# Attention over a graph's edge scores on one core: square roots of a0 in the split, one seed product per batch, and the accumulators emptied by VectorE

## The chip, the cores and the metric

The kernel runs on one core of a Trainium2 chip. Time is device microseconds of one launch. The kernel before was timed in three runs: median 258.79 us, 258.1 to 259.46. Engines are TensorE (PE, with its weight loads PEld), VectorE (DVE), ScalarE (ACT), GpSimd (POOL) and SyncE (SP), which issues the DMAs.

## The reference, cut to what matters

```python
# x (8, 1024, 128) float32; adj (8, 1024, 1024) int32, here 0 or 1; a0..a3 (128,)
h = maximum(layernorm(x), 0)
e_k = leaky_relu(einsum('bid,bjd->bij', h * a_k, h), 0.2)       # k = 0..3
alpha = where(adj == 1, e0, -9e15); alpha = where(adj == 2, e1, alpha); ...  # 3: e2, 4: e3
out = x + matmul(softmax(alpha, axis=-1), h)
```

With adj of 0 and 1 only e0 counts. A row with no edge has equal weights for all columns, so its output is the mean of h. The main path relies on both; a guarded path (not run here) covers other data.

## The kernel before, in words

There are B = 8 batches of T = 8 row tiles of 128 rows. The scores of a batch are symmetric, so only their upper triangle is computed, as nine pieces of 512 columns.

**Scores.** `normalise` (ScalarE) makes h. `turn_h` (TensorE) transposes half a batch into a bank, `turn`. `round_hT` (ScalarE, L701) rounds it to fp32r, hT_hi, and multiplies that by a0, haT_hi. `split_hT` (VectorE, L820) computes the two remainders, hT_lo and haT_lo. `score` (TensorE, L534) makes three fp32r products for each part of a piece. `below_zero` (ScalarE) and `leaky_scores` (VectorE) apply the leaky ReLU and keep row maxima; from these comes one shift for the batch, and `exponential` (ScalarE) writes e_sb.

**Products.** The adjacency is packed to bytes by `pack` (GpSimd, some by ScalarE) and transposed by DMA into w_t. For a tile t, `right_part` (VectorE, L863) multiplies codes and e_sb for the columns from t on; for the others `turn_left` (TensorE, L552) transposes e_sb into `left` and `left_part` (VectorE, L873) multiplies. The two write pm. `aggregate` (TensorE) adds eight f32 blocks of 129 columns (128 of h and a column of ones, which gives the row sum) to the accumulators: three PSUM banks with 3, 3 and 2 tiles (`BANKS`). `look` (VectorE, L878) searches the codes for other values than 0 and 1.

**The seed.** Every accumulator of a batch begins with 2^-106 times the sum of h over all rows, which decides only rows without an edge. GpSimd sums h over the tiles (`halve_rows`, `sum_rows`, L415 to L427) into hs1, and `round_sum` (L429) splits hs1 into two fp32r parts. `add_seed` (TensorE, L567) multiplies the constant matrix `tiny` with both parts for each bank: six fp32r products of 390, 390 and 260 columns, waiting bank by bank for the eviction of the batch before.

**Emptying.** `evict` (ScalarE, L728) copies the three banks to agg_sb; `invert` (VectorE) takes reciprocals of the row sums; `scale` and `add_x` (GpSimd) finish the output. The last batch is finished by VectorE straight from PSUM. `statistics` (VectorE, L811) reads x two batches ahead, and `norm_factors` (GpSimd, L400) makes the factors from it.

**Order.** Each engine has its own list, written out by hand: a loop over steps s = 8 to 73, with c = s // 8 and r = s % 8 (called step r of batch c here). In step s TensorE makes the scores of batch c, the left transposes of tile s-9 and the blocks of tile s-10 (a tile later for the first batch, for which the lags are one less); in VectorE's list right and left products are of tile s-9. So in the steps from r = 2 on, the blocks are those of batch c-1, and batch c-2 is evicted at the start of ScalarE's step 2. The turning of the next batch's halves is in steps 4 and 5, rounding and split in 5 and 6, statistics in steps 1 and 2 (four tiles each). Every engine works its list in order; semaphores couple them. GpSimd waits for VectorE's right product of the step, in three steps for its look as well, before it starts its own work (L478 to L482).

## Time and profile before

| | |
|---|---|
| median of 3 runs | 258.79 us |
| profiled execution | 261.18 us, span 259.4 us |
| PE busy | 227.4 us (88%) |
| PEld busy | 209.4 us (81%) |
| DVE busy | 211.6 us (82%) |
| ACT busy | 153.4 us (59%) |
| POOL busy | 135.5 us (52%) |
| DMA queue of the kernel | 77.3% of 16 engines' span |
| mean granted TensorE clock | 0.966 |

Busy time counts overlapping instructions of one engine once. Matmuls are pipelined, so the time between two starts tells more of their cost than the duration of one. The granted clock is at its full level (2.4 GHz) nearly throughout; the page shows its lower level (1.2 GHz) around 26 to 39 us, before the first batch's blocks begin.

### The profile page before, as it was taken

To read this page: it belongs to the slowest core of one execution; us is meant where nothing else is said; L and a number is where in the kernel's file an instruction comes from. 1 tells how busy PE (TensorE), PEld (TensorE's weight loads), DVE (VectorE), ACT (ScalarE), POOL (GpSimd) and SP (SyncE) were. 2 spreads that over 40 slices of the span, in tenths; PEclk is the share of its full clock that TensorE was granted. 3 is DMA by queue.
4 is the path that set the end of the run, shared out by engine and by line. 5 is a ranking of instruction groups with operands and counts; after the bars stand their busy time and mean duration, and the time that the engine had idled before them with its cause. 6 is when DMAs were issued, how large, how long until landed. Compare 5 with 4: busy or idle time off the path is not lost.

```text
span 259.4 us, 5160 instructions
## 1 busy us (share of the span) xinstructions
PE 227.4 (88%) x1714; PEld 209.4 (81%) x1714; DVE 211.6 (82%) x531; ACT 153.4 (59%) x250; POOL 135.5 (52%) x186
## 2 busy tenths in 40 slices
PE   7785449999898999899989999899999999999960
PEld 7763239988787899788988899789988899999960
DVE  3758676978898889987998899889898789779771
ACT  1857853575885676875686587667685566162000
POOL 3589399116475556555747647555635374502500
PEclk9999558999999999999999999999999999999996
DMA  5999989999577649964999779994997472300211
GB/s 162 387 267 168 252 291 337 311 248 310 114 184 216 219 146 317 256 202 165 240 310 233 193 128 180 258 238 145 253 223 208 163 178 45 101 3 0 81 33 57
DMA packets 60813, 50.71 MB, mean 195 GB/s; under 512 B 36208, under 2 KB 52592, under 8 KB 60784
## 3 DMA queue, kind: packets, MB, share of 16 engines
q1 hardware_dynamic: 60784, 50.35, 77.3%
q8 instruction: 15, 0.25, 0.4%
q14 instruction: 14, 0.11, 0.2%
HBM read 37.75 MB, written 4.19 MB: 162 GB/s over the span
## 4 chain that ended last, share of the span: by engine, by line
PE 48%; DVE 28%; DMA 8%; issue 7%; ACT 3%; SPq 2%; POOL 2%; DVEq 0%
PE acc L584 26%; PE scores L547 10%; PE left L563 8%; DVE e_sb L835 7%; DMA adj_sb<-in_adj 6%; DVE pm L876 5%; DVE pm L871 5%; DVE odd L882 3%; DVE stats L813 3%; ACT below L715 2%; DMA w_t<-w 2%; PE acc L578 2%; PE turn L521 2%; DVE hT_lo L823 2%; POOL w L398 2%
## 5 line engine op out<-in xcount | busy, mean ns | idle before, releaser
L584 PE MATMUL acc<-h_sb,pm 128*128 128x129 f32 x1024 | 125.6, 276 | 1.6 <-DVE pm L876 1.3
L584 PEld LDWEIGHTS acc<-h_sb,pm 128*128 128x128 f32 x1024 | 119.8, 192 | 4.0 <-issue 4.0
L715 ACT ACTIVATE below<-scores 128x512 f32<-128x512 f32 x68 | 40.5, 597 | 60.1 <-PE scores L547 58.6
L398 POOL TENSOR_SCALAR w<-adj_sb 128x1024 int8<-128x1024 uint32 x44 | 45.9, 1047 | 45.3 <-DVE pm L871 35.3
L835 DVE CUSTOM_DVE_ANT_0 e_sb<-scores,below 128x512 f32<-128x512 f32 x68 | 46.4, 685 | 24.6 <-ACT below L715 24.4
L871 DVE TENSOR_TENSOR pm<-w_t,e_sb 128x1024 f32<-128x1024 int8 (+3 forms) x64 | 56.6, 886 | 3.4 <-ACT e_sb L720 1.7
L720 ACT ACTIVATE e_sb<-e_sb,neg_shift 128x1024 f32<-128x1024 f32 (+1 forms) x40 | 42.0, 1057 | 10.7 <-DVE neg_shift L853 10.7
L547 PE MATMUL scores<-hT_hi,haT_lo 128*128 128x512 f32 (+3 forms) x90 | 36.5, 406 | 8.8 <-DVE row_max L835 4.9
L876 DVE TENSOR_TENSOR pm<-w_t,left 128x128 f32<-128x128 int8 (+6 forms) x56 | 38.1, 681 | 2.7 <-PE left L563 2.5
L563 PE MATMUL left<-ident,e_sb 128*128 128x128 f32 x224 | 34.3, 276 | 6.6 <-DVE pm L876 6.4
L563 PEld LDWEIGHTS left<-ident,e_sb 128*128 128x128 f32 x224 | 26.1, 141 | 13.9 <-issue 11.4
L444 POOL TENSOR_TENSOR o_sb<-agg_sb,inv 128x512 f32<-128x512 f32 x14 | 16.8, 1202 | 32.0 <-DVE pm L871 23.4
L698 ACT ACTIVATE h_sb<-x_sb,shift,rstd 128x128 f32<-128x128 f32 x64 | 27.5, 484 | 9.0 <-POOL shift L413 9.0
L547 PE MATMUL scores<-hT_hi,haT_hi 128*128 128x512 f32 (+3 forms) x90 | 32.0, 356 | 0.0
L547 PE MATMUL scores<-hT_lo,haT_hi 128*128 128x512 f32 (+3 forms) x90 | 31.8, 353 | 0.0
L547 PEld LDWEIGHTS scores<-hT_hi,haT_lo 128*128 128x128 f32 x90 | 17.4, 194 | 11.1 <-issue 5.9
L882 DVE SCALAR_TENSOR_TENSOR odd<-w_t,odd 128x512 int32<-128x512 int32 x32 | 25.3, 790 | 0.3
L726 ACT CAST w<-adj_sb 128x1024 int8<-128x1024 uint32 x20 | 20.7, 1037 | 0.0
L547 PEld LDWEIGHTS scores<-hT_hi,haT_hi 128*128 128x128 f32 x90 | 17.4, 193 | 2.1
L450 POOL TENSOR_TENSOR o_sb<-o_sb,x_sb 128x512 f32<-128x512 f32 x14 | 18.1, 1297 | 0.5 <-DVE pm L871 0.5
L813 DVE BATCH_NORM_STATS2 stats<-x_sb 128x6 f32<-128x128 f32 x64 | 13.8, 277 | 5.3 <-DMA x_sb<-in_x 5.3
L547 PEld LDWEIGHTS scores<-hT_lo,haT_hi 128*128 128x128 f32 x90 | 17.6, 196 | 0.3
(81 smaller groups left out, 220.4 us busy)
## 6 DMA issues: line engine op xcount, KB each, us to landing
adj_sb<-in_adj SPq DMA_DIRECT2D x32, 1024.0 KB, 6.0
x_sb<-in_x SPq DMA_DIRECT2D x7, 512.0 KB, 5.5
out<-o_sb SPq DMA_DIRECT2D x7, 512.0 KB, 3.2
w_t<-w SPq DMA_TRANSPOSE x64, 5.3
x_sb<-in_x SPq DMA_DIRECT2D x2, 256.0 KB, 3.2
out<-o_sb SPq DMA_DIRECT2D x2, 192.0 KB, 2.0
out<-o_sb SPq DMA_DIRECT2D x1, 128.0 KB, 1.8
a_col<-in_L_gnn_a SPq DMA_DIRECT2D x4, 0.5 KB, 6.2
```

The lines of the kernel that those rows point to most:

```text
L398: eng.tensor_scalar(codes_of, adj_of, 1.0, 0.0, ALU.mult, ALU.add).then_inc(packed, 1)
L547: ins = eng.matmul(bank[:, at:at + hi - lo], lhs[:, c % 2, rows], rhs[:, c % 2, cols], start=(n == 0), stop=(n == 2))
L563: ins = eng.transpose(left[:, i * P:(i + 1) * P], e_tile(b * T + i)[:, (t - i) * P:(t - i + 1) * P], ident[:, :])
L584: return eng.matmul(acc_block(i), pm[:, n % PS, i * P:(i + 1) * P], h_sb[:, n // T % HS, n % T, 0:D + 1], start=False, stop=(n % T == T - ...
L698: nc.scalar.activation(h_sb[:, c % HS, t, 0:D], x_sb[:, c % XS, t], ACT.Relu, bias=shift[:, c % 2, t:t + 1], scale=rstd[:, c % 2, t:t + 1] ...
L715: nc.scalar.activation(below[:, i % RS], score_bank(i), ACT.Relu, scale=SLOPE - 1.0).then_inc(below_ready, 1)
L720: nc.scalar.activation(e_sb[:, b % 3, lo:hi], e_sb[:, b % 3, lo:hi], ACT.Exp, bias=neg_shift[:, b:b + 1]).then_inc(e_ready, 1)
L813: eng.bn_stats(stats[:, t], x_sb[:, c % XS, t]).then_inc(stats_ready, 1)
L835: eng.tensor_tensor_reduce(e_piece(i), score_bank(i), below[:, i % RS], 1.0, -3.0e38, ALU.add, ALU.max, row_max[:, b % 2, k:k + 1]).then_i ...
L871: eng.tensor_tensor(pm[:, n % PS, t * P:N], codes(n)[:, t * P:N], e_tile(n), ALU.mult).then_inc(right_done, 1)
L876: eng.tensor_tensor(pm[:, n % PS, 0:t * P], codes(n)[:, 0:t * P], left[:, 0:t * P], ALU.mult).then_inc(left_done, 1)
L882: eng.scalar_tensor_tensor(odd[:, :], w_t[:, b % 2, u].bitcast(I32), OTHER_BITS, odd[:, :], op0=ALU.bitwise_and, op1=ALU.bitwise_or).then_ ...
```

## The change

Scores use the square root of |a0| on both sides: hT_hi is the rounded product of the turned tile and root_a, hT_lo its remainder (one VectorE operation instead of two), and haT_hi and haT_lo are these times the sign of a0 (`round_hT` and the new `sign_lo`, both ScalarE). GpSimd computes the root by a power, VectorE the sign, ahead of the first batch; a0's wait moves ahead of VectorE's statistics of batch 1.

The seed of a batch is one f32 product of 129 columns into `turn` (`sum_seed`, in step 0), copied to `seed` by ScalarE (`keep_seed`). The first block of each bank starts the bank itself. VectorE empties the banks in `evict`, adding `seed` while it does so; it does this at the start of its step 2, and ScalarE's copies go. The last batch is seeded in its banks, by three f32 products (`seed_banks`), once all three evictions of the batch before are done. `round_sum` goes. The statistics of step 2 move, two tiles to step 3 and two to step 5.

```diff
-        hs1 = sb("hs1", [P, W])
-        hs_hi = sb("hs_hi", [P, W], F32R)
-        hs_lo = sb("hs_lo", [P, W], F32R)
+        hs1 = sb("hs1", [P, 2, D + 1])
+        seed = sb("seed", [P, D + 1])
...
-                    eng.tensor_tensor(hs1[:, 0:D + 1], hs4[:, 0], hs4[:, 1], ALU.add).then_inc(summed, 1)
-                def round_sum(c):
-                    eng.wait_ge(summed, c + 1)
-                    if c:
-                        eng.wait_ge(seeded, c)
-                    eng.tensor_copy(hs_hi[:, :], hs1[:, :]).then_inc(rounded, 1)
-                    eng.wait_ge(rounded, 2 * c + 1)
-                    eng.tensor_tensor(hs_lo[:, :], hs1[:, :], hs_hi[:, :].bitcast(F32), ALU.subtract).then_inc(rounded, 1)
+                    if c >= 2:
+                        eng.wait_ge(seed_ready, c - 1)
+                    eng.tensor_tensor(hs1[:, c % 2], hs4[:, 0], hs4[:, 1], ALU.add).then_inc(summed, 1)
...
+                eng.wait_ge(abs_ready, 1)
+                eng.tensor_tensor(root_a[:, :], abs_a[:, :], half_col[:, :], ALU.pow).then_inc(root_ready, 1)
...
-                        eng.wait_ge(lo_ready, half + 1)
+                        eng.wait_ge(split, half + 1)
                     elif c:
-                        eng.wait_ge(lo_ready, 2 * c + half)
+                        eng.wait_ge(split, 2 * c + half)
+                        if c >= 3:
+                            eng.wait_ge(seed_kept, c - 2)
...
-                def add_seed(b):
-                    eng.wait_ge(rounded, 2 * b + 2)
+                def seed_banks(b):
+                    eng.wait_ge(summed, b + 1)
+                    eng.wait_ge(evicted, len(BANKS) * b)
                     for k, tiles in enumerate(BANKS):
+                        n = len(tiles)
+                        ins = eng.matmul(acc_rows(k, n), tiny[:, :], hs1[:, b % 2].unsqueeze(1).to_broadcast([P, n, D + 1]),
+                                         start=True, stop=False, skip_group_check=True)
+                    ins.then_inc(seed_ready, 1)
+                def sum_seed(b):
+                    eng.wait_ge(summed, b + 1)
+                    eng.wait_ge(split, 2 * min(b + 2, B))
+                    eng.matmul(turn[:, 0:D + 1], tiny[:, :], hs1[:, b % 2], start=True, stop=True).then_inc(seed_ready, 1)
+                def add_block(n, i):
+                    first = n % T == 0 and n // T < B - 1
+                    return eng.matmul(acc_block(i), pm[:, n % PS, i * P:(i + 1) * P], h_sb[:, n // T % HS, n % T, 0:D + 1],
+                                      start=first and i % PER_BANK == 0, stop=(n % T == T - 1), skip_group_check=True)
+                def await_bank(n, i):
+                    if n % T == 0 and i % PER_BANK == 0:
+                        b = n // T
                         if b:
-                            eng.wait_ge(evicted, 3 * (b - 1) + k + 1)
-                        else:
-                            eng.wait_ge(lo_ready, 4)
+                            eng.wait_ge(evicted, len(BANKS) * (b - 1) + i // PER_BANK + 1)
+                        elif i == 0:
+                            eng.wait_ge(split, 4)
...
+                        await_bank(n, i)
...
+                        sum_seed(c - 2)
                     n = at_step(s, LAG)
                     if n is not None:
-                        if n % T == 0:
-                            add_seed(n // T)
+                        if n == G - T:
+                            seed_banks(B - 1)
...
-                    nc.scalar.copy(hT_hi[:, c % 2, cols], bank).then_inc(hi_ready, 1)
+                    nc.scalar.activation(hT_hi[:, c % 2, cols], bank, ACT.Copy, scale=root_a[:, 0:1]).then_inc(hi_ready, 1)
                     eng.wait_ge(hi_ready, c * 4 + 2 * half + 1)
                     nc.scalar.activation(haT_hi[:, c % 2, cols], hT_hi[:, c % 2, cols].bitcast(F32), ACT.Copy,
-                                         scale=a_col[:, 0:1]).then_inc(hi_ready, 1)
+                                         scale=sign_a[:, 0:1]).then_inc(hi_ready, 1)
+                def sign_lo(c, half):
+                    cols = slice(half * HALF, (half + 1) * HALF)
+                    eng.wait_ge(split, c * 2 + half + 1)
+                    nc.scalar.activation(haT_lo[:, c % 2, cols], hT_lo[:, c % 2, cols].bitcast(F32), ACT.Copy,
+                                         scale=sign_a[:, 0:1]).then_inc(lo_ready, 1)
...
-                def evict(b):
+                def keep_seed(b):
+                    eng.wait_ge(seed_ready, b + 1)
                     if b:
-                        eng.wait_ge(scaled, 2 * b)
-                    for k, tiles in enumerate(BANKS):
-                        if k < 2:
-                            eng.wait_ge(acc_ready, 2 * b + k + 1)
-                        else:
-                            eng.wait_ge(agg_done, (b + 1) * T)
-                        n = len(tiles)
-                        nc.scalar.copy(agg_sb[:, tiles[0]:tiles[0] + n, 0:D + 1], acc_rows(k, n)).then_inc(evicted, 1)
+                        eng.wait_ge(evicted, len(BANKS) * b)
+                    nc.scalar.copy(seed[:, :], turn[:, 0:D + 1]).then_inc(seed_kept, 1)
...
+                for half in range(2):
+                    sign_lo(0, half)
...
-                    if r == 2 and 0 <= c - 2 < B - 1:
-                        evict(c - 2)
...
+                    if r in (6, 7) and c + 1 < B:
+                        sign_lo(c + 1, r - 6)
...
+                    if r == 0 and 2 <= c <= B:
+                        keep_seed(c - 2)
...
-                    eng.tensor_tensor(hT_lo[:, c % 2, cols], bank, hT_hi[:, c % 2, cols].bitcast(F32), ALU.subtract)
-                    eng.wait_ge(hi_ready, c * 4 + 2 * half + 2)
-                    eng.scalar_tensor_tensor(haT_lo[:, c % 2, cols], bank, a_col[:, 0:1], haT_hi[:, c % 2, cols].bitcast(F32),
-                                             op0=ALU.mult, op1=ALU.subtract).then_inc(lo_ready, 1)
+                    eng.scalar_tensor_tensor(hT_lo[:, c % 2, cols], bank, root_a[:, 0:1], hT_hi[:, c % 2, cols].bitcast(F32),
+                                             op0=ALU.mult, op1=ALU.subtract).then_inc(split, 1)
...
+                def evict(b):
+                    eng.wait_ge(seed_kept, b + 1)
+                    if b:
+                        eng.wait_ge(scaled, 2 * b)
+                    for k, tiles in enumerate(BANKS):
+                        if k < 2:
+                            eng.wait_ge(acc_ready, 2 * b + k + 1)
+                        else:
+                            eng.wait_ge(agg_done, (b + 1) * T)
+                        n = len(tiles)
+                        eng.tensor_tensor(agg_sb[:, tiles[0]:tiles[0] + n, 0:D + 1], acc_rows(k, n),
+                                          seed[:, :].unsqueeze(1).to_broadcast([P, n, D + 1]), ALU.add).then_inc(evicted, 1)
...
+                eng.tensor_scalar(sign_a[:, :], a_col[:, 0:1], 0.0, 2.0, ALU.is_ge, ALU.mult).then_inc(sign_ready, 1)
+                eng.wait_ge(sign_ready, 1)
+                eng.tensor_scalar(sign_a[:, :], sign_a[:, :], -1.0, None, ALU.add).then_inc(sign_ready, 1)
...
+                    if r == 2 and 0 <= c - 2 < B - 1:
+                        evict(c - 2)
...
-                    if r == 2 and c + 2 < B:
-                        statistics(c + 2, range(HT, T))
+                    if r == 3 and c + 2 < B:
+                        statistics(c + 2, range(HT, HT + 2))
+                    if r == 5 and c + 2 < B:
+                        statistics(c + 2, range(HT + 2, T))
```

## Rows read from the trace of the kernel before

**Rows 1.** Windows: each engine's busy us (instructions) in two batches.

```profile
110.20:138.20 28.00, 26.70 (x207) 24.67 (x208) 25.22 (x64) 19.58 (x32) 16.58 (x23) 1.00 0.83 225
...
194.20:222.20 28.00, 27.39 (x216) 25.48 (x215) 23.49 (x47) 15.87 (x23) 14.25 (x15) 1.00 0.54 143
```

**Rows 2.** The chain of waits in order of time, 110 to 147: start, us, what.

```profile
110.20 0.63 PE turn L521 x4
...
135.74 0.63 PE left L563 x4
...
138.22 0.63 PE turn L521 x4
...
142.27 0.82 DVE pm L876
...
144.07 1.79 PE acc L584 x16
145.86 1.38 PE scores L547 x6
```

**Rows 3.** Timeline of VectorE, 110 to 139: start, us, engine, line, operation.

```profile
119.31 0.69 DVE L835 CUSTOM_DVE_ANT_0 e_sb<-scores,below 128x512 f32<-128x512 f32 x1 [0.99 <-ACT below L715]
...
124.13 0.87 DVE L813 BATCH_NORM_STATS2 stats<-x_sb 128x6 f32<-128x128 f32 x4
...
125.33 1.63 DVE L871 TENSOR_TENSOR pm<-w_t,e_sb 128x896 f32<-128x896 int8 x1
...
132.27 2.25 DVE L882 SCALAR_TENSOR_TENSOR odd<-w_t,odd 128x512 int32<-128x512 int32 x2
...
136.72 0.69 DVE L823 TENSOR_TENSOR hT_lo<-turn,hT_hi 128x512 fp32r<-128x512 f32 x1
137.33 0.74 DVE L825 SCALAR_TENSOR_TENSOR haT_lo<-turn,a_col,haT_hi 128x512 fp32r<-128x512 f32 x1
```

**Rows 4.** Timeline of GpSimd, 110 to 139.

```profile
124.70 1.30 POOL L421 TENSOR_TENSOR hs<-h_sb 128x516 f32<-128x516 f32 x1
...
131.64 1.61 POOL L444 TENSOR_TENSOR o_sb<-agg_sb,inv 128x512 f32<-128x512 f32 x1
136.37 1.04 POOL L444 TENSOR_TENSOR o_sb<-agg_sb,inv 128x512 f32<-128x512 f32 x1 [3.12 <-DVE pm L871]
```

**Rows 5.** Timeline of TensorE, 110 to 139.

```profile
115.21 0.84 PE L563 MATMUL left<-ident,e_sb 128*128 128x128 f32 x6 [0.49 <-DVE pm L876]
...
122.62 2.02 PE L584 MATMUL acc<-h_sb,pm 128*128 128x129 f32 x16
...
126.39 1.95 PE L584 MATMUL acc<-h_sb,pm 128*128 128x129 f32 x16
```

**Rows 6.** Groups by form, the whole span: count, busy us, mean ns, idle before.

```profile
L707 ACT ACTIVATE haT_hi<-hT_hi,a_col 128x512 fp32r<-128x512 f32 x16 | 11.6, 723 | 0.5
L871 DVE TENSOR_TENSOR pm<-w_t,e_sb 128x896 f32<-128x896 int8 x8 | 11.4, 1431 | 0.1
L825 DVE SCALAR_TENSOR_TENSOR haT_lo<-turn,a_col,haT_hi 128x512 fp32r<-128x512 f32 x14 | 10.5, 748 | 0.1
...
L876 DVE TENSOR_TENSOR pm<-w_t,left 128x384 f32<-128x384 int8 x8 | 4.4, 549 | 0.0
```

**Rows 7.** The chain of waits at the first batch's seed and at the last one's.

```profile
38.05 1.73 PE acc L578 x6
...
232.09 0.97 PE acc L578 x6
```

**Rows 8.** Timeline of ScalarE: the first mask, and the last evictions.

```profile
16.05 1.06 ACT L715 ACTIVATE below<-scores 128x512 f32<-128x512 f32 x2
...
230.96 1.44 ACT L737 COPY agg_sb<-acc 128x387 f32<-128x387 f32 x3
```

**Rows 9.** Timeline of TensorE: the first scores, and a turning of batch 7.

```profile
13.33 0.40 PE L547 MATMUL scores<-hT_hi,haT_hi 128*128 128x512 f32 x1
...
193.82 0.63 PE L521 MATMUL turn<-ident,h_sb 128*128 128x128 f32 x4 [0.57 <-DVE haT_lo L825]
```

More of the change, by code:

```diff
@@ L116, in build @@
         ident = sb("ident", [P, P])
-        tiny = sb("tiny", [P, P], F32R)
+        tiny = sb("tiny", [P, P])
         neg_half = sb("neg_half", [P, T])
@@ L126, in build @@
         h_sb = sb("h_sb", [P, HS, T, W])
+        half_col = sb("half_col", [P, 1])
+        root_a = sb("root_a", [P, 1])
+        sign_a = sb("sign_a", [P, 1])
         hT_hi = sb("hT_hi", [P, 2, N], F32R)
@@ L197, in build @@
         abs_ready = sem("abs_ready")
+        sign_ready = sem("sign_ready")
+        root_ready = sem("root_ready")
+        split = sem("split")
         wide_ready = sem("wide_ready")
@@ L220, in build @@
         summed = sem("summed")
-        rounded = sem("rounded")
-        seeded = sem("seeded")
+        seed_ready = sem("seed_ready")
+        seed_kept = sem("seed_kept")
         inv_ready = sem("inv_ready")
@@ L453, in _ @@
                 eng.memset(neg_half[:, :], -0.5).then_inc(zeroed, 1)
-                eng.wait_ge(zeroed, 2)
+                eng.memset(half_col[:, :], 0.5).then_inc(zeroed, 1)
+                eng.wait_ge(zeroed, 3)
                 eng.affine_select(out=ident[:, :], in_=ident[:, :], compare_op=ALU.not_equal, fill=1.0,
@@ L470, in _ @@
                 sum_rows(0)
-                round_sum(0)
                 pack(T)
@@ L501, in _ @@
                         sum_rows(c)
-                        round_sum(c)
                 eng.wait_ge(flag_ready, 1)
@@ L545, in score @@
                         cols = slice(t * P + lo, t * P + hi)
-                        for n, (lhs, rhs) in enumerate(((haT_lo, hT_hi), (haT_hi, hT_lo), (haT_hi, hT_hi))):
+                        for n, (lhs, rhs) in enumerate(((haT_hi, hT_lo), (haT_lo, hT_hi), (haT_hi, hT_hi))):
                             ins = eng.matmul(bank[:, at:at + hi - lo], lhs[:, c % 2, rows], rhs[:, c % 2, cols],
@@ L575, in add_seed @@
                             eng.wait_ge(leaky_ready, PIECES)
-                        n = len(tiles)
-                        for part, sums in enumerate((hs_lo, hs_hi)):
-                            ins = eng.matmul(acc[:, k, 0:n * W], tiny[:, :], sums[:, :].unsqueeze(1).to_broadcast([P, n, W]),
-                                             start=(part == 0), stop=False, skip_group_check=True)
-                    ins.then_inc(seeded, 1)
-                def add_block(n, i):
-                    return eng.matmul(acc_block(i), pm[:, n % PS, i * P:(i + 1) * P], h_sb[:, n // T % HS, n % T, 0:D + 1],
-                                      start=False, stop=(n % T == T - 1), skip_group_check=True)
@@ L750, in _ @@
                     round_hT(1, half, FIRST_TURN[half])
+                for half in range(2):
+                    sign_lo(1, half)
                 for s in range(T, LAST):
                     c, r = s // T, s % T
-                    if r == 2 and 0 <= c - 2 < B - 1:
-                        evict(c - 2)
                     chunk = r + (c == 1)
@@ L935, in _ @@
                     statistics(0, range(half * HT, (half + 1) * HT))
-                eng.wait_ge(x_loaded[1], 16)
-                for half in range(2):
-                    statistics(1, range(half * HT, (half + 1) * HT))
                 eng.memset(odd[:, :], 0).then_inc(odd_ready, 1)
@@ L942, in _ @@
                                          op0=ALU.mult, op1=ALU.max).then_inc(abs_ready, 1)
+                eng.tensor_scalar(sign_a[:, :], a_col[:, 0:1], 0.0, 2.0, ALU.is_ge, ALU.mult).then_inc(sign_ready, 1)
+                eng.wait_ge(sign_ready, 1)
+                eng.tensor_scalar(sign_a[:, :], sign_a[:, :], -1.0, None, ALU.add).then_inc(sign_ready, 1)
                 eng.wait_ge(abs_ready, 1)
                 eng.tensor_copy(wide[:, :], abs_a[:, 0:1].to_broadcast([P, P])).then_inc(wide_ready, 1)
+                eng.wait_ge(x_loaded[1], 16)
+                for half in range(2):
+                    statistics(1, range(half * HT, (half + 1) * HT))
                 for half in range(2):
```

7 lines of the change are left out of this document (3 added, 4 removed).

## The prediction

> **What bounds the kernel now.** I read the page's busy shares first: no engine is full, but TensorE and VectorE are both above 80%, so neither share alone says which one sets the time. The second view is the engines' work by batch. The middle batches take 28.0 us each; in the one from 110.2 us TensorE is busy 26.7 us and VectorE 25.2 us, and in the last full one VectorE is down to 23.5 us (its statistics are over) while TensorE is at 27.4 us [rows 1]. So the bound changes hands inside a batch, and the third view, the chain of waits, says where. Take one mark that comes once a batch: the turning of the next batch's second half starts at 110.20 and again at 138.22, 28.02 us later [rows 2]. Between them lies one long stretch on VectorE, which from 119.31 on runs without a gap worth naming until its left product of tile 3, and TensorE waits for that one at 135.74 [rows 2, 3]. After that the chain is TensorE's, except at 142.27, where TensorE again waits for a left product; VectorE makes it late because the split of a half (0.69 and 0.74 us, shown for the half before) stands ahead of it [rows 2, 3]. The fourth view is VectorE beside GpSimd: the right product of tile 1, 128x896, takes 1.63 us here and 1.43 in the mean, although a product of its size reading the turned tile would take about 1.1 us (0.55 us at 384 columns [rows 6], plus 512 at 1.1 ns a column, the slope from there to 0.69 us at 512 [rows 3]). It started at 125.33, while GpSimd's halving of the rows ran from 124.70 for 1.30 us; the two looks from 132.27 on take 2.25 us and meet GpSimd's scaling (131.64, 1.61 us) in the same way [rows 3, 4].
>
> **The change, part by part, in one middle batch.** Times are those of the profiled run; I move its rows.
>
> *The split.* hT_lo becomes one fused operation, and haT_lo moves to ScalarE as a sign. VectorE loses the 0.69 us operation, 0.61 us in start-to-start spacing (136.72 to 137.33), for each half and keeps one of 0.75 us [rows 3, 6]. The first half's lies behind the critical left product of tile 3; it helps the left product of tile 4, which isn't late. The second half's stands ahead of the left product at 142.27: that comes 0.61 us sooner, TensorE is idle 0.49 us before the same place in the batch before [rows 5], its last scores' end a modelled one, and the chain moves by **-0.6**. The cover for ScalarE's added work, two operations of 0.72 us a batch [rows 6] less three evictions, is the slack until the next batch's first scores: the second sign can start when the second split is done (142.27-0.61, about 141.7) and TensorE wants it at its scores, 145.86-0.6 = 145.3 [rows 2], 3.6 us for one mask, one sign and possibly a pack. Without that cover up to 0.7 us a batch would come back. If the pointer scale lengthens hT_hi, it is to 0.72 us at most, the row of haT_hi; nothing waits for it alone.
>
> *The eviction on VectorE.* Three operations on 128x387, 387 and 258 with one operand in PSUM. No such row exists; the nearest is the left product (PSUM and SBUF, 128x384: 0.55 us [rows 6]), so 0.48+0.48+0.34 = **+1.3** in spacing. Lower bound: ScalarE's loss is a gain nowhere, so not below 1.2. Upper bound: the fused form at 512 columns, 0.75 us each, 2.25. I take 1.3, the same shape and port. It stands in the VectorE stretch, right behind step 1's statistics. Its wait for TensorE's last blocks is met: they end about 1.8 us after 122.62, at 124.4, and VectorE arrives at 125.33 (both move alike) [rows 3, 5]. Queued behind it are right product 1, leaky, left product 1: everything of steps 2 to 4.
>
> *The statistics.* Four tiles of step 2 (1.2 us, from 124.13 to 125.33 for the four of step 1 [rows 3]) leave the stretch; two come back in step 3 (+0.6); the other two go behind left product 4 in step 5, where VectorE stands idle for over 1 us. **-0.6** in the stretch.
>
> *GpSimd's halving.* It now runs beside statistics and eviction, and right product 1 starts after it: of its 1.63 us about 0.7 goes. The two statistics of step 3 run beside the scaling, so products and looks of step 4 meet about 0.6 us of it instead of 1.1: **-0.7 to -1.2** together, I take **-0.9**; 0 if the eviction itself is held up. What the row shows is that the product ended at 126.96, one uncontended product after the halving's end. The Trainium skill, SBUF - State Buffer, Who interferes with whom, has it as an exclusive lock between GpSimd and a VectorE instruction with two SBUF inputs, and none with at most one; by it the eviction, whose other input is in PSUM, isn't held. If it were held as the product is, the sum would be 0.65 us a batch worse. The rows of the split agree: beside GpSimd's scaling it took its usual 0.69 us (136.72 beside 136.37 [rows 3, 4]).
>
> *The seed.* Six products (0.97 us on the chain in the last batch [rows 7], **-1.0** on TensorE, their last ending at 126.39, where the blocks begin [rows 5]) become one 128x129 product, 0.22 us (a block's share of eight in 1.79 us [rows 2]), in step 0. TensorE isn't the last comer in steps 2 to 4, so this gives nothing in a middle batch by itself, but it makes room: the first block now waits for bank 0 on VectorE (about 0.5 us) and still starts earlier than 126.39. In step 0 the 0.22 us lie behind what VectorE waits for. GpSimd loses its rounding: off the path.
>
> Sum of a middle batch: -0.6 +1.3 -0.6 -0.9 = -0.8, and the first split's 0.61 us no longer makes the turning wait for VectorE; as I move the rows, the second turning stands 1.0 us earlier. I take **-1.0**, for the batches of c = 2 to 5: **-4.0**.
>
> *First batch (c = 1).* The seeds take 1.73 us on the chain, at the lower clock [rows 7]. They go; the first blocks then run in part at the lower clock, so -1.1 there, and -0.6 at the turning, which waits for haT_lo: **-1.7** (bounds -0.8 and -2.3).
>
> *Prologue.* Root and sign need a0 and a GpSimd power (1 us) that fits before the first pack; ScalarE's sequence (two more operations of 0.72 us ahead of the first sign) puts the first scores about 1.3 us later. But the first mask starts at 16.05, behind a normalisation, with scores ready by 13.33+0.40 [rows 8, 9]: covered, and right product 0 waits for the transposed codes anyway. **0** (up to +1).
>
> *Batch c = 6*, without statistics: TensorE is last nearly throughout, and at 193.82 waits 0.57 us for haT_lo [rows 9]. Seeds -1.0 held back by VectorE in steps 2 to 4, splits -0.6 twice: **-1.6** (bounds -0.7, -2.2). *c = 7*: no turning, **-0.9** (0, -1.2).
>
> *Last batch.* Its banks are seeded by three full f32 products of 387, 387 and 258 columns: at the blocks' 1.72 ns a column 1.78 us, against 0.97 on the chain now [rows 7]: +0.8. They wait for all three evictions; ScalarE's now run from 230.96 [rows 8], beside the blocks, and VectorE's last ends about 0.6 us after TensorE is ready: +0.6. One summing product in an idle-free stretch: +0.3. **+1.7** (bounds +0.8, +2.3).
>
> Sum: -1.7 -4.0 -1.6 -0.9 +1.7 = **-6.5 us**: 261.18 (span 259.4 and 1.8 around it) becomes 254.7. The profiled run was 0.9% above the median of 258.79, so the same 2.5% gives **252.4 us**.
>
> **Rivals.** (A) *The eviction fills what the statistics freed.* GpSimd's operations are released by VectorE's products, so they move with them, and collide elsewhere: the -0.9 goes. For it: GpSimd's idle time in the table ends mostly at products. Against: the halving is released by right product 0, ahead of the eviction. Middle batches then give -0.2 each, c = 6 -1.0, c = 7 -0.3: -0.8 -1.7 -1.3 +1.7 = -2.1, 256.7 us.
> (B) *VectorE becomes the bound and holds the accumulators.* Place: step 2, where TensorE's first block of the new batch waits for bank 0 and left product 1 comes 1.3 to 2.25 us later. At 0.75 us an operation, held up by the halving too, a middle batch costs 0.95+0.75 more than forecast, +0.7: +2.8, c = 1 -1.7, c = 6 and 7 -0.1, tail +2.3: +3.3, 262.1 us, slower. It decides from about 1.9 us of eviction a batch with the product still held, or 2.6 without. For it: VectorE has no gap in that stretch. Against: the 0.55 us row.
> (C) *The signs are late.* ScalarE reaches the second sign behind mask and pack, the first scores of a batch wait: +0.7 on six batches, -2.3 in all, 256.5 us. Against: 3.6 us of slack.
> (D) *More than forecast*: every collision avoided and c = 6 at its bound: -9, 249.9 us.
>
> **How the numbers follow.** Forecast 0.60, A 0.16, B 0.09, C 0.05, D 0.10. The forecast's own range from its bounds is 250.5 to 255.5. A measurement tells 0.5% (1.3 us) from no change. Faster: forecast, D, and most of A and C, 0.83. Same: the rest of A and C and the mild end of B, 0.08. Slower: 0.09. The range takes in A, C and D's middle and leaves out B and the ends: 249.6 to 257.3.
>
> **What would show it.** Turnings about 27.0 us apart in the middle; evictions of 0.55, 0.55 and 0.42 us; the 128x896 product near 1.0 us; no wait of TensorE before the left transposes of step 7; the first block of a batch waiting up to 0.5 us for an eviction; at the end three seeding products of 0.6 us. Evictions above 0.7 us, or a product of 1.6 us still beside the halving, would prove it wrong; so would scores that wait for the sign of haT_lo.

## The result, and the profile after

The changed kernel takes 257.98 us in the median of 20 runs (255.59 to 261.05), the kernel before 259.41 us in 20 runs beside it; the ratio is 0.9941, 95% interval 0.9916 to 0.9965. A second set of the same kernel gave 0.9964 (0.9928 to 0.9999). So it is faster by about half a per cent, 1.5 us, where 6.4 were forecast, and the time lies 0.7 us above the range. The profiled execution took 256.39 us (span 254.6). The ratios here and below compare runs in the chip's faster state alone and are not the quotients of the medians beside them.

The busy times of the page fell on TensorE and stood still on VectorE:

```profile
PE 220.7 (87%) x1686; PEld 203.9 (80%) x1686; DVE 211.2 (83%) x538; ACT 157.8 (62%) x252; POOL 136.6 (54%) x171
```

The windows of the same two batches, moved to their marks (columns as in [rows 1]; the last three numbers are the granted clock as a share of 2.4 GHz, the DMA's share and GB/s), say it by stage: TensorE has 1.0 us less to do in the middle batch, VectorE 0.3 us more.

```profile
106.25:134.25 28.00, 25.71 (x205) 23.86 (x204) 25.48 (x65) 20.03 (x32) 17.27 (x21) 1.00 0.89 226
190.00:218.00 28.00, 26.88 (x217) 25.23 (x216) 24.04 (x51) 16.33 (x23) 13.92 (x13) 1.00 0.53 141
```

The mark of the prediction, the start of the second turning of a batch, cuts both profiled executions into stages. c = 2 took 27.65 us before and 27.68 after; below, "a middle batch" is one of c = 3 to 5, which repeat within 0.02 us in most runs (late_scale: 26.66, 26.50, 26.48).

| stage, us | before | after | change | forecast |
|---|---|---|---|---|
| start to right product 0 of the first batch | 33.07 | 29.36 | -3.7 | 0 |
| from there to the first mark (c = 1) | 21.46 | 21.15 | -0.3 | -1.7 |
| a middle batch (110.20 to 138.22 and 106.25 to 134.30) | 28.02 | 28.05 | +0.03 | -1.0 |
| c = 6 | 27.59 | 26.17 | -1.4 | -1.6 |
| c = 7, mark to the seven left transposes | 33.17 | 32.59 | -0.6 | -0.9 |
| the last batch, seven left transposes to seven | 19.07 | 20.40 | +1.3 | +1.7 |

The -3.7 is no part of the change: in the second set's profile the same kernel reached that product at 32.91, and the ten other kernels tried below reached it at 29.4 to 32.6. It goes with when the first transfers land: the product waits 1.30 us for the transposed codes in the kernel before and 1.65 in the second set's profile, and not at all in this one. Without the -3.7 the two profiled spans differ by 1.1 us, near the 1.5 of the medians. Nearly all that is missing is in the batches c = 2 to 5, 4 x 1.0 us.

**One middle batch in three pieces.** Between two marks: turning to VectorE's mask product at the head of its long stretch (L857), 9.11 us before and 8.47 after; from there to TensorE's four left transposes, 16.43 and 17.33; from there to the next turning, 2.48 and 2.25. The first and the third piece gave what was forecast (-0.6 and -0.2). The second grew by 0.90 where it should have shrunk by 0.2. This is its timeline on VectorE after (start, us; lines answer to [rows 3]: L857 to L835, L893 to L871, L904 to L882):

```profile
114.72 0.69 DVE L857 CUSTOM_DVE_ANT_0 e_sb<-scores,below 128x512 f32<-128x512 f32 x1 [1.04 <-ACT below L737]
...
119.54 0.87 DVE L837 BATCH_NORM_STATS2 stats<-x_sb 128x6 f32<-128x128 f32 x4
...
120.74 1.32 DVE L917 TENSOR_TENSOR agg_sb<-acc,seed 128x387 f32<-128x387 f32 x3
121.98 1.08 DVE L893 TENSOR_TENSOR pm<-w_t,e_sb 128x896 f32<-128x896 int8 x1
...
123.90 1.09 DVE L893 TENSOR_TENSOR pm<-w_t,e_sb 128x768 f32<-128x768 int8 x1
124.92 0.68 DVE L904 SCALAR_TENSOR_TENSOR odd<-w_t,odd 128x512 int32<-128x512 int32 x1
...
127.14 0.79 DVE L893 TENSOR_TENSOR pm<-w_t,e_sb 128x640 f32<-128x640 int8 x1
127.85 2.98 DVE L904 SCALAR_TENSOR_TENSOR odd<-w_t,odd 128x512 int32<-128x512 int32 x2
130.75 0.68 DVE L857 CUSTOM_DVE_ANT_0 e_sb<-scores,below 128x512 f32<-128x512 f32 x1
```

Taking each operation from its start to the start of the next one, the evictions add 1.24, the statistics take 0.52 away, the 128x896 product loses 0.55 (1.08 beside 1.63), the two others change by +0.20 and -0.22, and the two looks add 0.73 (2.90 against 2.17): +0.9. Now GpSimd in the same stretch, which [rows 4] showed before:

```profile
120.11 1.29 POOL L427 TENSOR_TENSOR hs<-h_sb 128x516 f32<-128x516 f32 x1
123.15 1.05 POOL L404 TENSOR_SCALAR w<-adj_sb 128x1024 int8<-128x1024 uint32 x1 [1.75 <-DVE pm L893]
124.16 0.90 POOL L414 TENSOR_SCALAR neg_mean<-mv 128x4 f32<-128x4 f32 x1
125.14 0.52 POOL L415 TENSOR_SCALAR var_eps<-mv 128x4 f32<-128x4 f32 x1
125.74 1.02 POOL L417 TENSOR_TENSOR rstd<-var_eps,neg_half 128x4 f32<-128x4 f32 x1
...
127.12 1.72 POOL L404 TENSOR_SCALAR w<-adj_sb 128x1024 int8<-128x1024 uint32 x1
128.81 1.47 POOL L443 TENSOR_TENSOR o_sb<-agg_sb,inv 128x512 f32<-128x512 f32 x1
```

The halving (120.11) now lies beside statistics and eviction, and the product after it is short, as forecast. But the first two operations on the factors, 128x4 each and 0.20 and 0.19 us before, take 0.90 and 0.52: the first ends at 125.06, just behind the 128x768 product (124.99), the second at 125.66, just behind the look (125.60). The next pack therefore starts at 127.12, long after the look of step 3 that it used to wait for; it takes 1.72 us instead of 1.05 beside the 128x640 product and runs into the first look of step 4, and the scaling meets the second. The two looks take 1.42 and 1.53 us, where the look of step 3 takes 0.68. The chain of waits (start, us, what) names a line but not the cause: after the looks' line it has 1.30 us of "issue", time in which VectorE waited for nothing that the profile shows, and the rest of GpSimd's scaling (to 130.28) lies in it.

```profile
127.93 1.46 DVE odd L904
129.45 1.30 issue
130.75 0.68 DVE e_sb L857
```

On TensorE the wait before six left transposes [rows 5] is gone, and the one before four, 0.73 us in the kernel before, is 1.86; the first block of a batch waits 0.42 us for the eviction; no wait for splits is left at the turning of batch 7 [rows 9]; and at the end three full f32 seeds (x6, two records each) follow an eviction.

```profile
110.62 0.84 PE L565 MATMUL left<-ident,e_sb 128*128 128x128 f32 x6
...
121.41 2.02 PE L588 MATMUL acc<-h_sb,pm 128*128 128x129 f32 x16 [0.42 <-DVE agg_sb L917]
...
132.05 0.63 PE L565 MATMUL left<-ident,e_sb 128*128 128x128 f32 x4 [1.86 <-DVE pm L898]
...
188.52 0.60 PE L523 MATMUL turn<-ident,h_sb 128*128 128x128 f32 x4
...
226.79 1.97 PE L575 MATMUL acc<-hs,tiny 128*128 128x387 f32 x6 [0.58 <-DVE agg_sb L917]
228.61 1.95 PE L588 MATMUL acc<-h_sb,pm 128*128 128x129 f32 x16
```

The groups by form that answer to [rows 6] have the sizes of the split and the eviction as they were forecast, and the sign beside them:

```profile
L917 DVE TENSOR_TENSOR agg_sb<-acc,seed 128x387 f32<-128x387 f32 x14 | 7.0, 545 | 0.0
L917 DVE TENSOR_TENSOR agg_sb<-acc,seed 128x258 f32<-128x258 f32 x7 | 2.9, 415 | 0.0
...
L847 DVE SCALAR_TENSOR_TENSOR hT_lo<-turn,root_a,hT_hi 128x512 fp32r<-128x512 f32 x14 | 10.4, 746 | 3.4 <-ACT hT_hi L721 3.4
L721 ACT ACTIVATE hT_hi<-turn,root_a 128x512 fp32r<-128x512 f32 x14 | 9.5, 680 | 0.0
L729 ACT ACTIVATE haT_lo<-hT_lo,sign_a 128x512 fp32r<-128x512 f32 x16 | 11.2, 709 | 0.0
```

### The profile page after: what moved, and what is told of

It is laid out like the page before. It is cut to its first block, busy times and chain, and to the rows that moved or that the text cites. A ratio compares the mean times of both kernels' runs of the same rounds, so it can differ in the third digit from the quotient of the medians.

```text
span 254.6 us, 5115 instructions
## 1 busy us (share of the span) xinstructions
PE 220.7 (87%) x1686; PEld 203.9 (80%) x1686; DVE 211.2 (83%) x538; ACT 157.8 (62%) x252; POOL 136.6 (54%) x171
## 4 chain that ended last, share of the span: by engine, by line
PE 41%; DVE 39%; issue 10%; ACT 6%; POOL 1%; DMA 1%; DVEq 0%; ACTq 0%
PE acc L588 21%; PE left L565 8%; PE scores L549 8%; DVE pm L893 8%; DVE e_sb L857 8%; DVE odd L904 6%; DVE pm L898 5%; DVE agg_sb L917 3%; DVE stats L837 3%; ACT below L737 2%; ACT e_sb L742 1%; DVE mv L842 1%; PE turn L523 1%; DMA x_sb<-in_x 1%; ACT h_sb L715 1%
## 5 line engine op out<-in xcount | busy, mean ns | idle before, releaser
L404 POOL TENSOR_SCALAR w<-adj_sb 128x1024 int8<-128x1024 uint32 x44 | 50.3, 1150 | 46.8 <-DVE pm L893 41.3
L857 DVE CUSTOM_DVE_ANT_0 e_sb<-scores,below 128x512 f32<-128x512 f32 x68 | 46.5, 684 | 20.0 <-ACT below L737 19.9
L893 DVE TENSOR_TENSOR pm<-w_t,e_sb 128x1024 f32<-128x1024 int8 (+3 forms) x64 | 52.0, 813 | 0.9 <-ACT e_sb L742 0.8
L549 PE MATMUL scores<-hT_lo,haT_hi 128*128 128x512 f32 (+3 forms) x90 | 36.4, 404 | 6.1 <-ACT haT_lo L729 5.3
L443 POOL TENSOR_TENSOR o_sb<-agg_sb,inv 128x512 f32<-128x512 f32 x14 | 17.4, 1245 | 29.3 <-DVE pm L893 19.6
L549 PE MATMUL scores<-hT_hi,haT_lo 128*128 128x512 f32 (+3 forms) x90 | 31.9, 354 | 0.0
L904 DVE SCALAR_TENSOR_TENSOR odd<-w_t,odd 128x512 int32<-128x512 int32 x32 | 31.5, 986 | 0.3
```

Of the source, the lines that this page charges most:

```text
L404: eng.tensor_scalar(codes_of, adj_of, 1.0, 0.0, ALU.mult, ALU.add).then_inc(packed, 1)
L549: ins = eng.matmul(bank[:, at:at + hi - lo], lhs[:, c % 2, rows], rhs[:, c % 2, cols], start=(n == 0), stop=(n == 2))
L857: eng.tensor_tensor_reduce(e_piece(i), score_bank(i), below[:, i % RS], 1.0, -3.0e38, ALU.add, ALU.max, row_max[:, b % 2, k:k + 1]).then_i ...
L893: eng.tensor_tensor(pm[:, n % PS, t * P:N], codes(n)[:, t * P:N], e_tile(n), ALU.mult).then_inc(right_done, 1)
L904: eng.scalar_tensor_tensor(odd[:, :], w_t[:, b % 2, u].bitcast(I32), OTHER_BITS, odd[:, :], op0=ALU.bitwise_and, op1=ALU.bitwise_or).then_ ...
```

## The experiments

The theory: GpSimd's operations and VectorE's products and looks, which read two SBUF operands, keep each other waiting; the statistics, which read one, were the cover under which GpSimd's factors passed, and the change took that cover away. The rival: VectorE is simply full, with 1.3 us of eviction in a stretch that had no gap, and its order matters little. All ratios are to the kernel before, which was run beside each. Each kernel has 4 to 12 runs; where the intervals of two ratios overlap, the totals do not tell two variants apart, and the stages of the profiled executions, one for each kernel, have to speak. A diff is against the changed kernel unless it says otherwise.

**again**: the changed kernel once more.

> The changed kernel itself once more, to see what of its profiled 256.4 us is the start. Theory (collisions eat the middle): turnings again 28.0 to 28.1 us apart in the middle and the time within 255.6 to 259.4, near 0.994 of before; the start until the first right product may differ by some us between two profiles. Rival (the profile was a lucky one in its middle): turnings other than 28.05 apart.

Measured: 259.06 us, ratio 0.9964 (0.9928 to 0.9999). The gain is real and small. Middle batches 28.05 to 28.06 us again; the stretch up to the first right product is what moved.

**late_scale**: GpSimd's first scaling and the next batch's first factors go to step 4.

```diff
-                        if r == 3:
+                        if r == 4:
                             scale(b, 0)
-                    if r == 2 and c + 2 < B:
+                    if r == 4 and c + 2 < B:
                         norm_factors(c + 2, 0, mv_ready, moments_ready, rstd_ready, shift_ready)
```

> The changed kernel, with GpSimd's first scaling and the factors of batch c+2's first half moved from steps 3 and 2 to step 4, behind the two looks. Theory (the middle's gain went into GpSimd's operations that meet VectorE's products and looks): the two looks of step 4 take 1.4 us instead of 2.98, turnings come 26.5 to 27.0 us apart instead of 28.05, about -5 us in all, ratio to before near 0.975. Rival (VectorE is the bound through its own eviction, collisions are only where its slack shows): turnings stay above 27.7 and the ratio stays at 0.99 or above.

Measured: 251.7 us, ratio 0.963 (0.9556 to 0.9703). Turnings come about 26.5 us apart (c = 4 and 5: 26.49), 1.56 less, with not one operation less on any engine. The looks of step 4 on VectorE are back at their own length, and TensorE's wait is nearly gone:

```profile
127.07 0.79 DVE L893 TENSOR_TENSOR pm<-w_t,e_sb 128x640 f32<-128x640 int8 x1
127.78 1.41 DVE L904 SCALAR_TENSOR_TENSOR odd<-w_t,odd 128x512 int32<-128x512 int32 x2
```

```profile
130.41 0.63 PE L565 MATMUL left<-ident,e_sb 128*128 128x128 f32 x4 [0.31 <-DVE pm L898]
```

A full VectorE could not have given this. The collisions that these two moves avoid cost 1.5 us a middle batch.

**stats_back**: the statistics return to step 2, eviction and split stay.

```diff
-                    if r == 3 and c + 2 < B:
-                        statistics(c + 2, range(HT, HT + 2))
-                    if r == 5 and c + 2 < B:
-                        statistics(c + 2, range(HT + 2, T))
+                    if r == 2 and c + 2 < B:
+                        statistics(c + 2, range(HT, T))
```

> The changed kernel with the statistics of before, all four tiles of the second half in step 2. Theory (GpSimd's factors and its pack ran beside these statistics, and lost that cover when they moved): the two looks of step 4 and the right products of 768 and 640 columns lose less than they do now, and the middle batches get longer by no more than 0.3 us, ratio 0.990 to 0.998. Rival (moving the statistics gave the stretch 0.6 us, as forecast): each of four middle batches gets 0.6 to 1.2 us longer, ratio 1.003 to 1.01.

Measured: 256.42 us, ratio 0.988 (0.9822 to 0.9939); 27.85 us a middle batch. 0.6 us more work in the stretch, and yet 0.2 us less a batch than the changed kernel. GpSimd shows why: beside the four statistics (123.07 to 124.3) the factors take 0.20 us again, the pack 1.05. (The last line is VectorE's.)

```profile
122.43 1.05 POOL L404 TENSOR_SCALAR w<-adj_sb 128x1024 int8<-128x1024 uint32 x1 [1.75 <-DVE pm L893]
123.44 0.20 POOL L414 TENSOR_SCALAR neg_mean<-mv 128x4 f32<-128x4 f32 x1
123.72 0.19 POOL L415 TENSOR_SCALAR var_eps<-mv 128x4 f32<-128x4 f32 x1
123.99 1.02 POOL L417 TENSOR_TENSOR rstd<-var_eps,neg_half 128x4 f32<-128x4 f32 x1
...
126.02 1.05 POOL L404 TENSOR_SCALAR w<-adj_sb 128x1024 int8<-128x1024 uint32 x1 [0.69 <-DVE odd L904]
127.03 1.60 POOL L443 TENSOR_TENSOR o_sb<-agg_sb,inv 128x512 f32<-128x512 f32 x1
...
124.36 0.91 DVE L893 TENSOR_TENSOR pm<-w_t,e_sb 128x768 f32<-128x768 int8 x1
```

One pair of these rows does not fit the theory: the power (rstd, 123.99, 1.02 us) overlaps the 128x768 product (124.36, 0.91 us) for 0.65 us, and both keep the time that they have elsewhere. The kernel before has the same (128.61, 1.03 us, beside 128.97, 0.91 us). The other way round the power is held: behind a 128x640 product that starts 0.01 us ahead of it, it takes 1.69 us (before_spread, 43.69). So in the middle batches it was the two small operations ahead of the power that needed the cover; why a running power holds no product was not tried.

**before_spread**: the other way round, the kernel before with this one edit (the same lines, signs exchanged).

> The kernel before with one edit: four tiles of statistics leave step 2, two go to step 3 and two to step 5. Theory (statistics, which read one SBUF operand, are the cover under which GpSimd's small operations and its halving pass): GpSimd's two factor operations of 128x4 grow from 0.2 us to 0.5 to 0.9 us, the pack and the scaling behind them start later and meet the products and looks of step 4, looks of a pair grow from 2.2 toward 3 us; of the 0.6 us that leaves the stretch ahead of step 4 at most 0.2 us is seen, so turnings stay 27.8 to 28.1 us apart and the ratio is 0.995 to 1.002. Rival (the spreading is worth its 0.6 us, and only the eviction disturbs GpSimd): turnings 27.4 us apart, ratio 0.985 to 0.99.

Measured: 260.45 us, ratio 1.0049 (1.0012 to 1.0087), turnings 28.42 us apart instead of 28.02. The spreading alone makes the kernel slower, with no eviction on VectorE at all: the factors grow exactly as in the changed kernel. The theory had allowed 28.1 at most, so it had the sign and not the size; and it had the looks of step 4 grow toward 3 us, where they stay at 2.25 and the 128x640 product grows instead, from 1.00 us to 1.42.

```profile
127.89 0.90 POOL L408 TENSOR_SCALAR neg_mean<-mv 128x4 f32<-128x4 f32 x1
128.87 0.52 POOL L409 TENSOR_SCALAR var_eps<-mv 128x4 f32<-128x4 f32 x1
...
131.16 1.42 DVE L871 TENSOR_TENSOR pm<-w_t,e_sb 128x640 f32<-128x640 int8 x1
```

The same two small operations in the kernel before:

```profile
128.05 0.20 POOL L408 TENSOR_SCALAR neg_mean<-mv 128x4 f32<-128x4 f32 x1
128.33 0.19 POOL L409 TENSOR_SCALAR var_eps<-mv 128x4 f32<-128x4 f32 x1
```

**late_norm**: of late_scale's two edits only the second, the factors.

> The changed kernel with only the factors of batch c+2's first half moved from GpSimd's step 2 to step 4; the first scaling stays in step 3. Theory (these factors, waiting behind two-input products, push pack and scaling into the looks): pack starts behind the look of step 3 without a wait, the scaling then meets the right product of 640 columns for 0.6 us instead of the looks, middle batches 27.0 to 27.4 us, ratio 0.975 to 0.983. Rival (the scaling alone is what the looks meet, wherever the factors are): looks still above 2.2 us for two, middle batches 27.7 or more, ratio 0.987 or above.

Measured: 253.81 us, ratio 0.9767 (0.971 to 0.9825); 27.03 us a middle batch. The scaling then runs at 126.47 for 1.04 us, the 128x640 product at 126.85 is held to 1.34, and the looks are free (1.41): of 1.56 us the factors alone are worth 1.02, the scaling 0.54.

```profile
126.85 1.34 DVE L893 TENSOR_TENSOR pm<-w_t,e_sb 128x640 f32<-128x640 int8 x1
128.11 1.41 DVE L904 SCALAR_TENSOR_TENSOR odd<-w_t,odd 128x512 int32<-128x512 int32 x2
```

With the factors out of the way, and nothing else changed, the middle batch has the length that was forecast for it (27.0).

**before_late_scale**: both GpSimd edits in the kernel before.

> The kernel before, with the same two moves on GpSimd (scaling and factors to step 4), nothing of the change. Theory (the change is worth what was forecast once GpSimd's work stands out of its way): middle batches 27.0 to 27.5 us, since the right product of 896 columns still meets the halving, ratio to before 0.983 to 0.99, so the change is worth 2 to 2.5% on top (late_scale was at 0.963). Rival (nearly all of late_scale's gain is the move's and the change itself is worth little in any order): ratio 0.965 to 0.975.

Measured: 257.26 us, ratio 0.9905 (0.9872 to 0.9939); 27.61 us a middle batch (27.0 to 27.5 had been expected), the 128x896 product still 1.62 beside the halving. Against it late_scale is at 0.963/0.9905 = 0.972 (the two intervals together leave about 0.01 either way), and its middle batches are 1.12 us shorter. In an order in which GpSimd keeps out of the way, the change is worth 2.8%, about the 2.5% that was forecast for it in the order as it stands.

**late_stats_back**: late_scale with the statistics back in step 2.

> The changed kernel with both GpSimd moves (next batch's first factors and the first scaling in step 4) and the statistics back in step 2 as before. Theory: once no GpSimd work stands in steps 2 and 3, the statistics cover nothing, and the spreading is worth what was forecast for it: turnings 26.5 + 0.5 = about 27.0 us apart, 2 to 3 us slower than with the spread statistics (251.7 us), ratio about 0.973. Rival (VectorE's order does not matter any more, because TensorE is the later one in steps 2 to 4 once the collisions are gone): turnings 26.5 us apart and ratio 0.963 again.

Measured: 252.7 us, ratio 0.972 (0.9621 to 0.9819), 27.02 to 27.04 us a middle batch against 26.49. So the spreading is worth its 0.5 us once GpSimd's factors are elsewhere; beside them it costs 0.2 (stats_back) or 0.4 (before_spread).

**act_evict**: ScalarE empties the banks again at its step 2, VectorE not; the batch's seed is left out of what it writes, so rows without an edge come out otherwise. The diff shows the two operations only; the loop around them and its waits move too.

```diff
-                        eng.tensor_tensor(agg_sb[:, tiles[0]:tiles[0] + n, 0:D + 1], acc_rows(k, n),
-                                          seed[:, :].unsqueeze(1).to_broadcast([P, n, D + 1]), ALU.add).then_inc(evicted, 1)
...
+                        nc.scalar.activation(agg_sb[:, tiles[0]:tiles[0] + n, 0:D + 1], acc_rows(k, n), ACT.Relu,
+                                             bias=tiny[:, 0:1]).then_inc(evicted, 1)
```

> The changed kernel with ScalarE emptying the banks at the start of its step 2; it adds the constant 2^-106 instead of the batch's seed (the seed product and its copy still run), so rows without an edge come out otherwise. It leaves the eviction's 1.24 us a batch out of VectorE. Theory (eviction costs what was forecast, and its length decides when GpSimd's work meets VectorE's): middle batches 0.8 to 1.8 us shorter than 28.05, ratio near 0.975. Rival (VectorE isn't the one that ends last): less than 0.4 us a batch, ratio above 0.988.

Measured: 254.0 us, ratio 0.9772 (0.9701 to 0.9843), 27.34 us a middle batch. 1.24 us of VectorE's work goes, and the middle batch is 0.71 shorter and no more, because the eviction had kept the halving and the 128x896 product apart; here they meet again (1.61 us instead of 1.08), and the looks are as long as in the changed kernel:

```profile
119.68 1.61 DVE L907 TENSOR_TENSOR pm<-w_t,e_sb 128x896 f32<-128x896 int8 x1
...
126.09 2.97 DVE L918 SCALAR_TENSOR_TENSOR odd<-w_t,odd 128x512 int32<-128x512 int32 x2
```

**old_split**: the two VectorE operations of the old split, no root and no sign. The diff shows VectorE's part; ScalarE's sign of haT_lo goes, and the waits for `split` become waits for `lo_ready`.

```diff
-                    eng.scalar_tensor_tensor(hT_lo[:, c % 2, cols], bank, root_a[:, 0:1], hT_hi[:, c % 2, cols].bitcast(F32),
-                                             op0=ALU.mult, op1=ALU.subtract).then_inc(split, 1)
+                    eng.tensor_tensor(hT_lo[:, c % 2, cols], bank, hT_hi[:, c % 2, cols].bitcast(F32), ALU.subtract)
+                    eng.wait_ge(hi_ready, c * 4 + 2 * half + 2)
+                    eng.scalar_tensor_tensor(haT_lo[:, c % 2, cols], bank, a_col[:, 0:1], haT_hi[:, c % 2, cols].bitcast(F32),
+                                             op0=ALU.mult, op1=ALU.subtract).then_inc(lo_ready, 1)
```

> The changed kernel with the split of before: two VectorE operations for each half, no root, no sign; the seed, the eviction on VectorE and the spread statistics stay. Theory (the split did what the forecast said, and the order's collisions ate another term): turnings of middle batches about 28.6 us apart instead of 28.05 (VectorE's second operation of the second half stands ahead of the left product of step 7 again, and TensorE waits before the left x6 again), batch c = 6 about 27.2 instead of 26.17; in all 4 to 5 us slower than the changed kernel, ratio to before about 1.01. Rival (the split's saving had no worth on the path, since VectorE's later stretch sets the pace anyway): turnings still 28.05 apart, ratio 0.995, the time of the changed kernel.

Measured: 263.65 us, ratio 1.016 (1.0105 to 1.0216); turnings 28.87 us apart (+0.82), c = 6 26.99 (+0.82). The split is worth 0.8 us a batch and about 2% in all; what the rest of the change brings in this order is a loss. TensorE's wait before the six transposes is back beside the longer one:

```profile
116.38 0.84 PE L565 MATMUL left<-ident,e_sb 128*128 128x128 f32 x6 [0.51 <-DVE pm L888]
...
137.82 0.63 PE L565 MATMUL left<-ident,e_sb 128*128 128x128 f32 x4 [1.86 <-DVE pm L888]
```

**late_seed**: the last batch's seeds are added behind its last transposes, onto banks that its first blocks have begun, and wait for no eviction.

```diff
-                    eng.wait_ge(evicted, len(BANKS) * b)
...
-                                         start=True, stop=False, skip_group_check=True)
+                                         start=False, stop=False, skip_group_check=True)
...
-                    first = n % T == 0 and n // T < B - 1
+                    first = n % T == 0
...
+                    seed_banks(B - 1)
...
-                        if n == G - T:
-                            seed_banks(B - 1)
```

> The changed kernel; the last batch's three seeding products stand ahead of its last two tiles' blocks instead of ahead of its first, where TensorE waits 1.27 us for a left product, and no longer wait for evictions. Theory (the tail costs the 1.6 us that it has grown by): from the left transposes of batch 7's tile 7 to those of batch 8's 18.8 us instead of 20.4, about 0.5 us of the seeding stays visible at the end, time 1.1 us less, ratio 0.990 to 0.992. Rival (the tail is VectorE's anyway): no change from 0.995.

Measured: 257.77 us, ratio 0.9902 (0.9862 to 0.9941). The last batch takes 19.16 us instead of 20.40; its first blocks wait for nothing. The total alone would not tell it from the changed kernel's 0.9941 and 0.9964.

```profile
227.44 0.27 PE L565 MATMUL left<-ident,e_sb 128*128 128x128 f32 x1
227.55 1.97 PE L587 MATMUL acc<-h_sb,pm 128*128 128x129 f32 x16
```

**both**: late_scale and late_seed together.

> late_scale and late_seed together: the version that the experiments point to. Theory: the gains add, 0.963 less 0.005, ratio 0.955 to 0.961, about 249.5 us where before is 260. Rival (with the middle shorter the seed's product or the tail's waits stand elsewhere): 0.963 again.

Measured: 248.54 us, ratio 0.9538 (0.9488 to 0.9588), the fastest here: 4.6% below the kernel before, with 26.48 to 26.51 us a middle batch and 18.31 for the last one. (Its c = 2 took 28.38 us, against 27.25 in late_scale; why was not looked into.)

## Why the prediction was wrong, step by step

**The step that failed** is "GpSimd's halving", -0.9 in each middle batch. It has two halves. The first, the 128x896 product free of the halving, came (-0.55 of 0.7). The second, "the two statistics of step 3 run beside the scaling, so products and looks of step 4 meet about 0.6 us of it instead of 1.1", was the wrong way round: looks +0.73, products -0.02, the sum of all +0.16 instead of -0.9. The statistics of step 3 (126.47 to 127.2) ran beside the end of the factors, and the scaling came only at 128.81, beside the looks. I asked what would cover the scaling and not what had covered the operations ahead of it. The statistics of step 2, which I counted only as 1.2 us of VectorE's work, were the cover of the first two; [rows 4] did not have them, since at 0.20 us they looked like nothing. The rule that I cited, the Trainium skill, SBUF - State Buffer, Who interferes with whom, was the right one to look at, and the rows of evictions (545 ns with the halving beside them), statistics (0.87 us for four throughout), packs, scalings and the two small operations agree with it. Applied to every GpSimd operation in the stretch instead of to two, it would have pointed at those two. The trace differs from it in one place: in stats_back a product of 0.91 us starts under a power of 1.02 us, and neither grows. before_spread, stats_back and late_norm show the step alone: spreading the statistics costs 0.4 and 0.2 us a batch, and moving the factors away gives 1.0.

**Rival A** named this mechanism, collisions elsewhere, and gave it 0.16. Its 256.7 us is the nearest of the five; it still allowed only for the gain to vanish (-0.2 a middle batch), where the looks got longer by more than the rest gained (+0.03 a middle batch). My reason against it was that the halving is released ahead of the eviction; that was true, and beside the point. That its time comes near is in part luck: its middle batches were too good by 0.2 each, its c = 6 and c = 7 (-1.0 and -0.3) too poor by 0.4 and 0.3.

**The split**: -0.6 for the second half came (turning to stretch -0.64), the first half's gave 0.23 at the next turning. old_split has them together at 0.82.

**The eviction**: 1.24 against 1.3, sizes 545 and 415 ns; what it costs on the path, 0.71, is from act_evict. Rival B, with 0.75 us each, is out. **The statistics**: -0.52 against -0.6; late_stats_back has them at 0.54.

**The seed** on TensorE: the room that it was to make is there (1.0 us less work in the middle batch), and TensorE spends it waiting, 0.42 us for the eviction and 1.86 before the four transposes. **c = 6**: -1.4 against -1.6, with its looks at 2.25, where GpSimd has no factors left to make, and the product beside the halving at 1.55, since no statistics stand ahead of the eviction there. **c = 7**: -0.6 against -0.9. **The last batch**: +1.3 against +1.7: seeds 1.82 against 0.97 (+0.85), the wait 0.58; late_seed takes 1.24 of it back.

**The first batch**: -0.3 in the profiled pair against -1.7. This pair is a poor measure of it. Two other profiles with the change's order there (again, late_seed) took 19.95 us each, two with the order of before (before_spread, before_late_scale) 22.15 and 22.06, against 21.46: -1.5 to -2.2 with these. In the profiled execution of the changed kernel the first transfers landed early and GpSimd's packs met the looks (one of 1.52 us and a pair of 2.25, in again 0.68 and 1.41). What decides which of the two happens was not tried. **The prologue**: no cost can be seen in its spread of 29.4 to 33.1 us.

**The signs** (rival C): none was late; TensorE waits for haT_lo 5.3 us in the whole profile, 3.9 of it at the first scores of c = 1, where the chain of waits runs past right product 0 and not through this wait. The pointer scale lengthens hT_hi to 680 ns, within its bound.

## What to carry to other kernels

Where two engines keep each other off a memory, list for the whole critical stretch which instructions of the one can run beside which of the other, the shortest ones too: here one of 0.20 us, caught beside a product, delayed all that stood behind it by 0.7 us. An operation that only seems to take time may be the cover of something else; before moving it, ask what ran beside it. And before giving up a change that shifts work between engines, move the third engine's instructions around it: here two moved calls gave 3.1% where the change itself had given 0.6%.

## What the runs showed of the hardware

A GpSimd operation on 16 bytes a partition is not cheap by being small: 0.20 us for 128x4 beside statistics, 0.90 us beside a 128x768 product, ending 0.07 us after the product does. It goes in both directions: a 128x640 product takes 1.34 us beside the scaling (late_norm) and 0.79 without it, and a GpSimd pack beside that product and a look takes 1.72 us instead of 1.05. The power of the same small size is held too when a product starts ahead of it (1.69 us in before_spread, 1.93 in act_evict beside the 128x1024 product, 1.02 otherwise), but a product that starts while it runs is not (128x768, 0.91 us in stats_back and in the kernel before). A VectorE operation with one operand in PSUM went on at full speed beside GpSimd in the profiles shown (545 ns for the eviction, 0.68 for the mask product L857).

In the changed kernel's profile the granted clock fell to its lower level, 1.2 GHz, at about 26.6 us, while TensorE waited 3.90 us for haT_lo, and was back at its upper level, 2.4 GHz, by 37.0. Sixteen blocks and the operation behind them start 3.01 us apart in the slower stretch (34.14 to 37.15, mean granted clock 0.55) and 1.71 us at the upper level (38.28 to 39.99). In the kernel before, the clock was still at its lower level at 40.20, so its first blocks (from 39.58) began at it too, behind 1.88 us of seeds. Without the seeds the first sixteen blocks took 2.71 to 3.65 us in the profiles of again, late_seed, late_scale, old_split and the changed kernel, with them 2.36 to 3.11 in those of before, before_spread and before_late_scale: part of what the seeds had taken went into slower blocks, and how much differed from profile to profile with when the clock came back.
